# Delta-rule decoder layer in float32: another order of first-stage work in the gaps of the recurrence

**Profiler page.** How to read it: one execution, slowest core, us unless ns; L and a number is a source line. 1 busy time by engine, 2 the same in 40 slices (tenths; PEclk the granted TensorE clock), 3 DMA queues, 4 the chain that set the end, 5 groups by cost and what they waited for, 6 DMA issues and landing times. The chain is left out here.

```text
span 4542.5 us, 121318 instructions
## 1 busy us (share of the span) xinstructions
PE 3966.6 (87%) x50142; PEld 3044.9 (67%) x50142; DVE 2703.9 (60%) x6183; ACT 1735.3 (38%) x4067; POOL 415.6 (9%) x793
## 2 busy tenths in 40 slices
PE   5888888888888888888888887699999998989996
PEld 4677777777767777767777776566666666656653
DVE  4777767766776776777677676344444443212224
ACT  3433433443343343344334332255555554112224
POOL 0010001001001100100100110000000000400004
PEclk9999899999999989999999998899999999899998
DMA  1000000000000000000000000300000001411113
GB/s 64 5 9 2 9 9 2 9 9 3 9 2 9 9 2 9 9 2 9 9 2 9 7 2 7 136 20 18 18 18 16 18 18 65 165 53 45 47 45 103
DMA packets 71468, 113.93 MB, mean 25 GB/s; under 512 B 7552, under 2 KB 59392, under 8 KB 68992
## 3 DMA queue, kind: packets, MB, share of 16 engines
q1 hardware_dynamic: 64896, 90.39, 5.8%
q0 software_dynamic: 6144, 16.79, 1.2%
HBM read 67.57 MB, written 39.58 MB: 24 GB/s over the span
## 5 line engine op out<-in xcount | busy, mean ns | idle before, releaser
L1081 POOL COPY XB<-gram 32x128 f32<-32x128 f32 (+1 forms) x640 | 287.3, 449 | 2492.6 <-DVE gram L870 2337.2
L905 DVE TENSOR_TENSOR XB<-XB,tmp 128x31 f32<-128x31 f32 (+15 forms) x992 | 340.6, 343 | 34.0
L1360 ACT ACTIVATE x_sc<-x_sc,x_mx 128x256 f32<-128x256 f32 x512 | 253.7, 497 | 277.9 <-DVE x_mx L1428 277.9
L902 DVE TENSOR_TENSOR tmp<-NB,XB 128x31 f32<-128x31 f32 (+15 forms) x992 | 339.4, 342 | 30.8
L1428 DVE CUSTOM_DVE_ANT_0 x_sc<-x_ps_s,x_am 128x256 f32<-128x256 f32 x512 | 186.5, 421 | 266.5 <-PE x_ps_s L1273 266.4
L302 PE MATMUL pj<-big,kc 64*64 64x192 f32 x2048 | 209.8, 337 | 80.0 <-DVE gram L870 68.3
L407 PE MATMUL ps_out<-gram,u_sb 64*64 64x64 f32 x2048 | 253.8, 225 | 0.0
L408 PE MATMUL ps_out<-gram,w_sb 64*64 64x64 f32 x2048 | 253.6, 224 | 0.0
L405 PE MATMUL ps_out<-big,st 64*64 64x64 f32 x1536 | 231.8, 248 | 22.1 <-ACT w_sb L702 21.6
L406 PE MATMUL ps_out<-big,st 64*64 64x64 f32 x1536 | 220.6, 225 | 0.0
L302 PEld LDWEIGHTS pj<-big,kc 64*64 64x64 f32 x2048 | 147.7, 139 | 107.3 <-issue 95.6
(11 more groups left out here) (255 smaller groups left out, 9708.3 us busy)
## 6 DMA issues: line engine op xcount, KB each, us to landing
xd_scratch<-x_zeros SPq DMA_DIRECT2D x1, 9088.0 KB, 39.1
f_xtok<-xd_scratch SPq DMA_DIRECT2D x71, 128.0 KB, 2.1
yd_scratch<-f_xtok SPq DMA_DIRECT2D x71, 128.0 KB, 1.7
xin<-in_xT SPq DMA_DIRECT2D x16, 256.0 KB, 4.4
y<-in_xT SPq DMA_DIRECT2D x16, 256.0 KB, 3.0
x_scratch<-x SPq DMA_DIRECT2D x16, 256.0 KB, 3.0
x_x<-x_scratch SPq DMA_DIRECT2D x16, 256.0 KB, 3.1
x_cx<-in_ctxT SPq DMA_DIRECT2D x16, 256.0 KB, 3.1
```

What stands on the lines that cost most here:

```text
L902: dve.tensor_tensor(t, NB[:, s + 1:HALF, s:s + 1].to_broadcast([P, n, m]), XB[:, s:s + 1, 0:m].to_broadcast([P, n, m]), ALU.mult).then_inc ...
L905: dve.tensor_tensor(XB[:, s + 1:HALF, 0:m], XB[:, s + 1:HALF, 0:m], t, ALU.subtract).then_inc(inv, 1)
L1081: pool.tensor_copy(dv[rows, s, cs, :, :], G[h][rows, s, cs, :, half * HALF:half * HALF + HALF]).then_inc(S["diag"], 1)
L1360: act.activation(sc[:, h % SB, qt, :], sc[:, h % SB, qt, :], ACT.Exp, scale=-1.0, bias=mx[:, h % SB, qt:qt + 1], accum_out=sums[:, h % SB, ...
```

**Starting point.**

- measured, median of 3: 4543.1 us
- profiled execution: 4544.22 us
- its span: 4542.5 us
- TensorE busy: 3966.6 us (87%)
- VectorE busy: 2703.9 us (60%)
- ScalarE busy: 1735.3 us (38%)
- GpSimd busy: 415.6 us (9%)
- granted TensorE clock, mean: 0.935 of full speed

**Reference program.**

```python
q, k, v = (xn @ Wq.T), (xn @ Wk.T), (xn @ Wv.T)          # per head
alpha, aR = sigmoid(xn @ Wa.T + ba), sigmoid(xn @ WaR.T + baR)
beta, gamma = sigmoid(xn @ Wb.T + bb), sigmoid(xn @ Wg.T + bg)
def step(S, R):                                          # for each token
    kn = k_t / max(norm(k_t), 1e-12)
    r = clip(v_t - S^T kn, -1, 1)
    S = a_t * S;  S = S + b_t * kn (v_t - kn^T S)
    R = aR_t * R; R = R + g_t * kn (r - kn^T R)
    o_t = S^T q_t + R^T q_t
x = layernorm(x + (o @ Wo.T + x))
```

**Change tried.** All of it is the order of work in the first block's period and the waits that this order needs.

- Projections 0 to 3 (the two decays) sit in the first three gaps, and the Grams of u1 begin in the third gap instead of the fifth; the sixteenth Gram sits in the fourteenth gap instead of the eleventh. Each use of a bank now waits for the one before it, whichever it is.
- The scalings of queries, keys and columns by decays are spread over the first three gaps. Those of the queries were at the end of the period before. Key normalisation is in the last gap, before the last inversion steps, instead of after them.
- The inversion does 2, 2, 7, 10, 18, 19, 25 and 27 of its 31 steps by the gaps 11 to 18 (counted from zero), instead of 0, 4, 8, 12, 15, 18, 21 and 25.
- ScalarE copies the even quarters of the turned blocks (two of four copies that VectorE made), ahead of its first eviction of the join. The decay exponentials and one inverse exponential of u2 go into the gaps.

```diff
-SCAN, KEYS, KEYS_R, COLS, YMEAN, YVAR, XMEAN, XVAR, WO, P0 = range(200, 210)
-FILL = [(P0, KEYS), (P0 + 1, YMEAN, KEYS_R), (P0 + 2, COLS), (P0 + 3, YVAR),
-        (XMEAN, 0, 1), (2, 3, SCAN), (4, 5, 6), (7, 8, SCAN), (9, 10, XVAR),
-        (11, 12), (13, 14, 15), (), (WO,), (P0 + 4,),
-        (), (P0 + 5,), (P0 + 6, P0 + 7), (P0 + 8,), ()]
-
-STEPS = {11: 0, 12: 4, 13: 8, 14: 12, 15: 15, 16: 18, 17: 21, 18: 25}
+SCAN, NORM, COLS, QUERIES_R, KEYS_R, COLS_R, YMEAN, YVAR, XMEAN, XVAR, WO = range(200, 211)
+EXPS_S, EXPS_R, KC_S, GATED, LN, QUERIES_S, KEYS_P, KEYS_S, TAKE_Y, V3, WO3, Q0, Q1, JOIN_A, JOIN_B = range(240, 255)
+EVICT_A, EVICT_B, TURNED_EVEN, Q_S0, Q_S1, Q_R0, Q_R1 = range(260, 267)
+P0 = 220
+
+FILL = [(QUERIES_S, COLS, KEYS_P, YMEAN, P0, KEYS_S),
+        (QUERIES_R, COLS_R, P0 + 1),
+        (KEYS_R, P0 + 2, P0 + 3, SCAN, 0),
+        (),
+        (1,),
+        (2, YVAR, 3),
+        (4, 5),
+        (6, 7, 8),
+        (XMEAN, 9, 10),
+        (11, SCAN, XVAR, 12),
+        (13, 14),
+        (P0 + 4,),
+        (),
+        (15,),
+        (),
+        (P0 + 5, EXPS_S, KC_S, P0 + 6),
+        (P0 + 7, WO),
+        (),
+        (NORM, P0 + 8, GATED, EXPS_R)]
+STEPS = [0, 0, 0, 0, 0, 0, 0, 0, 0, 0, 0, 2, 2, 7, 10, 18, 19, 25, 27]
+PE_TAIL = (V3, WO3, Q0, JOIN_A, Q1, JOIN_B)
+ACT_TAIL = (V3, Q_S0, Q_R0, TURNED_EVEN, EVICT_A, Q_S1, EVICT_B, Q_R1)
+DVE_TAIL = (LN, TAKE_Y)
+Q_ORDER = [i for i in ACT_TAIL if i in (Q_S0, Q_S1, Q_R0, Q_R1)]
+QS_COPIED = 1 + max(Q_ORDER.index(Q_S0), Q_ORDER.index(Q_S1))
...
-        xt_all = kc[:, :, :, :, :].rearrange("p s j c t -> p (s j c t)")[:, 0:HALF * HALF].rearrange("p (b t) -> p b t", t=HALF)
+        xt_all = kc[:, 1, :, :, :].rearrange("p j c t -> p (j c t)")[:, 0:HALF * HALF].rearrange("p (b t) -> p b t", t=HALF)
...
                 else:
                     c, part = (i - 8) // 2, 2 + i % 2
-                if i < 2:
-                    free = free[i]
-                elif i < 10:
-                    free = after("g_masked", u, i - 1)
-                else:
-                    free = after("kcn_ready", u, 2 * c) if i % 2 else after("g_masked", u, 8 + c)
-                need = {0: [after("kc_ready", u, 1), after("qrs_ready", u, 1), after("kr_ready", u, 2)],
+                need = {0: [after("kc_ready", u, 1), after("kr_ready", u, 2)],
                         8: [after("kc2_ready", u, 1), after("krr_ready", u, 1)]}
                 bk = bank(u, part, free, *need.get(i, []))
                 if part < 2:
...
@@ -442,20 +461,32 @@
 
                 xv_new = [after("xv_ready", b0 + 1, 1)] if h1 == 0 else []
                 gaps = iter(FILL)
-                free = [after("t2_neg", u0, 2), after("t2_neg", u0, 4), after("g_masked", u1, 3 * NC),
-                        after("kcn_ready", u1, 2 * NC)]
-                if u2 is not None:
-                    gram_free = [after("a_exp", u2, 6), after("a_exp", u2, 8)]
-                    join_free = [after("bg_exp", u2, 8), after("n2_clamped", u2, 2)]
-                else:
-                    gram_free, join_free = free[0:2], free[2:4]
+                last_in = [after("t2_neg", u0, 2), after("t2_neg", u0, 4)]
+
+                def emptied(i):
+
+                    if i < 8:
+                        return after("g_masked", u1, i + 1)
+                    if i < 4 * NC:
+                        c = (i - 8) // 2
+                        return after("kcn_ready", u1, 2 * c + 2) if i % 2 else after("g_masked", u1, 9 + c)
+                    n = i - P0
+                    return (after("a_exp", u2, 2), after("a_exp", u2, 4), after("a_exp", u2, 6), after("a_exp", u2, 8),
+                            after("k_copied", u2, 1), after("k_copied", u2, 2), after("n2_clamped", u2, 1),
+                            after("n2_clamped", u2, 2), after("bg_exp", u2, 8))[n]
+
+                def taken(i):
+                    free = last_in[i % 2]
+                    last_in[i % 2] = emptied(i)
...
@@ -488,11 +519,17 @@
                     s2_up(u0, h0, c, *([after("q_copied", u1, 4)] if c == 0 else []))
                     s2_out(u0, h0, c, *([after("v_copied", u1, c)] if c else []))
                     fill()
-                s1_v(u1, h1, NC - 1, after("o_copied", u0, NC))
-                s2_wo(u0, h0, NC - 1)
-                if u2 is not None:
-                    s1_q(u2, h2, 0)
-                join(u1, h1, join_free, lambda g: s1_q(u2, h2, 1) if g == 0 and u2 is not None else None)
+                for i in PE_TAIL:
+                    if i == V3:
+                        s1_v(u1, h1, NC - 1, after("o_copied", u0, NC))
+                    elif i == WO3:
+                        s2_wo(u0, h0, NC - 1)
+                    elif i in (Q0, Q1) and u2 is not None:
+                        s1_q(u2, h2, i - Q0)
+                    elif i == JOIN_A:
+                        join_a(u1, h1, last_in)
+                    elif i == JOIN_B:
+                        join_b(u1, h1)
 
             pe.wait_ge(weights, 16 * NW)
             pe.wait_ge(consts, 1)
...
             def s1_inverse(u, h, s):
 
-                if s == 0 and (not isinstance(u, int) or u > 0):
-                    act.wait_ge(*after("xt_ready", u - 1, 4))
+                if s == 1 and (not isinstance(u, int) or u > 0):
+                    act.wait_ge(*after("xt_odd", u - 1, 2))
+                    act.wait_ge(*after("xt_even", u - 1, 2))
                 spv = sp[:, s, :].rearrange("p (j c t) -> p j c t", j=JU, c=NC)
                 act.activation(kc[:, s, :, :, 1:SEG], spv[:, :, :, 1:SEG], ACT.Exp).then_inc(S["kc_exp"], 1)
 
-            def s1_q(u, h, g):
-                act.wait_ge(*after("s1_full", u, 10 + g))
-                for slot in (QR_R, QR_S):
+            def s1_q(u, h, slot, which=(0, 1)):
+                for g in which:
+                    act.wait_ge(*after("s1_full", u, 10 + g))
                     act.activation(big[h][:, slot, 2 * g:2 * g + 2, :, 1:SEG],
                                    (ps_ks if g == 0 else ps_up)[:, :, :, :].rearrange("p s j t -> p (s j t)").rearrange(
                                        "p (j c t) -> p j c t", j=2, c=NC), ACT.Copy).then_inc(S["q_copied"], 1)
...
@@ -680,7 +725,16 @@
                         act.activation(t1s[r + HALF:r + C, 16 * g:16 * g + 16, :],
                                        pj[g][r + HALF:r + C, :].rearrange("p (b t) -> p b t", t=HALF), ACT.Copy,
                                        scale=-1.0).then_inc(S["t1_neg"], 1)
-                between()
+
+            def turned_even(u, h):
+                gm = G[h][:, :, :, :, :].rearrange("p s c j w -> p (s c j) w")
+                act.wait_ge(*after("xt_turned", u, 1))
+                for q in (0, 2):
+                    act.activation(gm[HALF * q:HALF * q + HALF, :, 0:HALF], xt_all[HALF * q:HALF * q + HALF, :, :],
+                                   ACT.Copy).then_inc(S["xt_even"], 1)
+
...
@@ -714,8 +767,17 @@
                     for i in next(gaps):
                         if 8 < i < 4 * NC and i % 2:
                             s1_turned(u1, h1, (i - 9) // 2)
-                        elif i >= P0 and u2 is not None:
-                            s1_project(u2, h2, i - P0)
+                        elif P0 <= i < P0 + 9:
+                            if u2 is not None:
+                                s1_project(u2, h2, i - P0)
+                        elif i == EXPS_S and u2 is not None:
+                            s1_exps(u2, h2, 0)
+                        elif i == EXPS_R and u2 is not None:
+                            s1_exps(u2, h2, 1)
+                        elif i == KC_S and u2 is not None:
+                            s1_inverse(u2, h2, 0)
+                        elif i == GATED and u2 is not None:
+                            s1_gated(u2, h2)
                         elif i == YMEAN and last_b is not None:
...
@@ -737,13 +799,19 @@
                     fill()
                     s2_out(u0, h0, c)
                     fill()
-                s1_v(u1, h1, NC - 1)
-                if u2 is not None:
-                    for s in range(2):
-                        s1_exps(u2, h2, s)
-                    s1_q(u2, h2, 0)
-                    s1_gated(u2, h2)
-                join(u1, h1, lambda: s1_q(u2, h2, 1) if u2 is not None else None)
+                for i in ACT_TAIL:
+                    if i == V3:
+                        s1_v(u1, h1, NC - 1)
+                    elif i == EVICT_A:
+                        evict_a(u1, h1)
+                    elif i == TURNED_EVEN:
+                        turned_even(u1, h1)
+                    elif i == EVICT_B:
+                        evict_b(u1, h1)
+                    elif i in (Q_S0, Q_S1) and u2 is not None:
+                        s1_q(u2, h2, QR_S, (i - Q_S0,))
+                    elif i in (Q_R0, Q_R1) and u2 is not None:
+                        s1_q(u2, h2, QR_R, (i - Q_R0,))
 
             act.preload_act_table_set("natural_log_exp_and_others")
```

(170 more changed lines are left out.)

5 lines of the change are left out of this document (1 added, 4 removed).

**Estimate beforehand.** TensorE and VectorE limit the 87.6 us period in turn, VectorE during the inversion. Gains 2.2 + 1.15 less 1.22, part lost again, leave 1.6 us per period, times 31 is 50 us: 4493 us, range 4425 to 4560.

**After the run.** The edit saved 2.5% of the run time.

The changed kernel took 4427.73 us (median of 4, 4424.13 to 4429.64) against 4536.7 us before, a ratio of 0.975 (95% interval 0.9735 to 0.9765): 109 us faster, about 3.5 us in each of the 31 periods. The profiled execution took 4429.25 us, its span is 4427.4 us.

A forecast was written before the change was run, and what follows sets the result against it.

The forecast's parts named there:

- the sum: First-stage period: 2.2 + 1.15 - 1.22, about 2.1 us; a fifth to a third lost again, leaving 1.6 us, times 31.
- The Gram waits: TensorE's waits for masked Grams and rhs rows: about half of 4.5 us per period goes, counted as 2.2 us.
- The sixteenth Gram: Ahead of the inversion: this Gram no longer stands before it, saving 1.15 us per period.
- Key normalisation: On VectorE, moved from behind the inversion to ahead of its last four steps: costs 1.22 us per period.
- ScalarE's exponentials in the last chunk: Decay exponentials between the last chunk's u and w copies: lose a fifth to a third of about 2.1 us.
- The even copies on ScalarE: Before the join's first eviction: two copies counted as nothing, since TensorE is still busy with the query projection.

**Why the kernel gained twice what was predicted.**

The forecast was faster, by 50 us; the kernel gained 109 us. The direction held. The step that failed is the sum. It left out two gains that the traces put at about 81 us together (the clock behind the wait for masks, and a shorter end of the period). It also counted a loss of some 15 us that did not show, and put at nothing a loss of 36 us that came.

**Main cause.** A scan of 2.31 us stood on VectorE ahead of the second chunk's residual (v less pred, the chain's prediction) and of the mask that the seventh Gram waited for. TensorE stood still for about 2.2 us in each of 31 periods (68.3 us of waits before, none after), in a stretch that stands in series with the inversion, and in 21 of 30 periods the v projection behind the wait ran slowly. Moving only that scan in the old kernel took it from 4538.75 to 4471.67 us, 67 us or about 60% of the gain; the waits fell to 16.9 us and v was slow in no period. Putting the scan and two Grams back into the new kernel cost 65 us and brought 77.3 us of waits back.

**The Gram waits, predicted to give 2.2 us per period.** Measured 65 to 67 us, 2.1 to 2.2 us per period: the size held, but by luck, for the reason given did not. It was said that spreading the Grams removes the waits, and that half of them, Grams' and rhs rows' alike, goes. In fact the Grams' wait goes whole and the rhs rows' nearly not at all (69.4 to 63.2 us), and it is the scan's move that mattered: with the Grams alone put back the kernel lost 7 us. With the scan alone put back, its five executions took from 4431.68 to 4481.05 us, a loss of 4 to 53 us with no wait for masks in the one trace. Whether the slower executions waited for masks or lost time in another way is open, for none of them has a trace.

**The sixteenth Gram, predicted 1.15 us per period.** Right: with it put back the kernel took 4457.02 us, 29 us or 0.94 us per period more.

**Key normalisation, predicted to cost 1.22 us.** Nearly right by the trace: the inversion's stretch grew from 30.41 to 31.38 us, 0.97 us. No run isolates it, and what the move gave back at the end of the period is in the last term below.

**ScalarE's exponentials in the last chunk, predicted to lose a further 0.5 us.** Not borne out by the trace. The last chunk's w, the matmuls behind its residual, did come later in the inversion: 18.5 us into it before and 21.3 us after, where the layer norm runs. Not all of that is ScalarE's doing, as the sixteenth Gram (1.15 us) now stands there as well. But the inversion keeps VectorE busy throughout, and its stretch grew by 0.97 us, less than the 1.22 us of key normalisation alone. A later w shows no cost in that stretch. No run moves the exponentials alone.

**The even copies on ScalarE, counted as nothing.** Wrong. With the copies back on VectorE the kernel took 4391.79 us, so they cost 36 us, 1.2 us per period. The argument was that TensorE is still busy with the query projection while ScalarE copies for 2.13 us. In the periods where the layer norm runs, every second one, that hides all but 0.67 us of the join's delay. But the matmuls that follow then run slowly, at a granted clock of 0.73 on average where it is 1.00 with the copies on VectorE, and by pred the delay is 2.93 us.

**What the sum left out.** The terms so far come to 65 us for scan and Grams, 29 for the sixteenth Gram, less 30 for key normalisation (0.97 us times 31) and 36 for the copies, which is 28 us of 109. Two things that the prediction did not count make up the rest as far as it can be told, both read from the traces and isolated by no run. The first is the clock behind the wait for masks: the v projection and the w behind it took 1.65 and 0.91 us on average before and 1.09 and 0.68 us after, 0.8 us per period or 25 us. (With scan and Grams put back v was slow in 5 of 30 periods only, against 21 of 30 in the kernel before, so little of this is in the 65 us.) The second is the end of a period, from the transpose that ends the inversion to the next pred: over 24 periods a mean of 17.19 us in the kernel before, and of 15.90 us in the changed kernel with the even copies back on VectorE, although the layer norm's mean matmuls, 1.03 us, moved into every second one. That is 1.8 us per period or 56 us. All of it lies at the ends where the layer norm runs (17.18 to 13.29 us; the others grew, 17.20 to 18.51 us). There the granted clock from u, the period's first matmuls, to pred averaged 0.66 before and 1.00 in the kernel with the copies back on VectorE. In the kernel before, VectorE made there the layer norm's output xn behind key normalisation and two query scalings, and the first projection waited for it, 17.7 us in all; now the layer norm comes first at the end of VectorE's period, and the wait is gone. In the kernel before such a start looked like this, on TensorE:

```profile
1000.71 3.54 PE L245 MATMUL pj<-xn,w_a 128*128 128x256 f32 x8 [0.52 <-DVE xn L810]
1004.18 0.68 PE L383 MATMUL ps_pred<-u_sb,gram 64*64 64x64 f32 x16
1004.79 1.99 PE L245 MATMUL pj<-xn,w_a 128*128 128x256 f32 x8
```

```profile
1000.70:1004.20 3.50, 3.49 (x10) 2.52 (x10) 2.22 (x2) 2.10 (x3) 0.00 (x0) 0.54 0.02 5
1004.80:1006.60 1.80, 1.80 (x10) 1.61 (x9) 0.72 (x2) 0.32 (x1) 0.00 (x0) 1.00 0.00 0
```

A group of eight such matmuls takes 3.54 us and then, just behind, 1.99 us; the granted clock was 0.54 over the first and 1.00 over the second. How these 56 us split between the layer norm's place, the key normalisation and scalings that left the end of the period, and the clock is open. That the terms add up to just 109 us is chance, for none of them is known to a microsecond: the trace of the kernel before alone is 7.5 us over its median.

**The clock.** The prediction priced each wait at its own length. That misjudged the copies and left out the gain behind the wait for masks and a part, of unknown size, of that at the end of the period. Behind the 2.25 us wait before the seventh Gram the granted clock averaged 0.69 from 1112 to 1115 us, a mix of the two levels 1.2 and 2.4 GHz, and the v matmuls took 1.81 us where they take 1.09 us. This agrees with the Trainium skill, "TensorE: Matmul & The Clock Gate", section "What's actually happening", which says that a clock gate follows how busy TensorE has recently been. The wait alone does not settle it: with the scan and two Grams put back the waits came to 77.3 us, but v was slow in only 5 of 30 periods.

**What to carry to other kernels.**

When a wait repeats once per period, do not stop at the instruction that it names: read the timeline of the releasing engine for what stood in front of that instruction. Here the named mask took about 0.5 us and was not the cause; the 2.3 us scan, four instructions ahead of it, could run two gaps earlier. Before moving a copy off a busy engine, ask whether that engine ends the stretch and what the copy delays on the other: here 1.40 us freed on VectorE against 2.13 us ahead of ScalarE's first eviction made a net loss of 36 us.

**What the runs showed of the hardware.**

- The same copies (32 x 1024, float32, SBUF to SBUF) took 2.13 us for two on ScalarE and 1.40 us for two on VectorE.
- A single order of instructions can run at two speeds: with the scan alone put back, one execution took 4431.68 us at a granted clock of 0.941, one 4464.87 us at 0.932, and three about 4480.5 us at 0.927 to 0.929. The changed kernel's four lie within 5.5 us.
- A delay of 0.67 us in the join, with the even copies on ScalarE, had grown to 2.93 us at the next pred: the opening matmuls took 2.01 and 2.74 us at a granted clock of 0.62 with the copies on ScalarE, and 1.13 and 1.89 us at 1.00 with them on VectorE.
- A wait of TensorE of 2.2 to 2.6 us in each period was followed by a slow v projection in 21 of 30 periods of one kernel and in 5 of 30 of another (the changed one with scan and Grams put back). The wait's length alone did not tell which.
